# A transformer block chain on one core: first stage in a new order, a deeper second stage, and maxima spread over the partitions by TensorE

**Profile.** The page is one execution under the profiler, slowest core; times in us unless marked ns, Lnnn a source line. Parts: engine busy times, 40 slices in busy tenths (PEclk is TensorE's granted clock), DMA queues, the critical chain, the costliest instruction groups (busy, mean ns, idle before and its releaser), DMA issues.

```text
span 1928.9 us, 41408 instructions
## 1 busy us (share of the span) xinstructions
PE 1556.6 (81%) x14699; PEld 881.5 (46%) x14699; DVE 1324.3 (69%) x2568; ACT 1278.7 (66%) x2677; POOL 1165.6 (60%) x1571
## 2 busy tenths in 40 slices
PE   2789999999999962314688999999999999998863
PEld 1345555555555531103334445555545555544452
DVE  4345666556655633634789999999999999988431
ACT  1366677766677632216578888888888888886453
POOL 0143333432343322836787889999999999987354
PEclk9699999999999965556699999999999999999886
DMA  2000000000000005313333333333333333332100
GB/s 95 1 3 3 3 3 3 3 3 4 3 3 3 3 1 211 128 68 119 112 119 115 116 126 115 105 112 115 110 114 114 110 110 118 97 100 70 31 17 11
DMA packets 85562, 129.95 MB, mean 67 GB/s; under 512 B 21617, under 2 KB 57073, under 8 KB 84849
## 3 DMA queue, kind: packets, MB, share of 16 engines
q1 hardware_dynamic: 85360, 127.31, 20.3%
HBM read 105.25 MB, written 22.02 MB: 66 GB/s over the span
## 4 chain that ended last, share of the span: by engine, by line
PE 21%; POOL 17%; issue 6%; ACT 5%; DVE 4%; DMA 1%; SPq 1%; POOLq 0%; ACTq 0%; DVEq 0%
POOL x_all L2291 5%; POOL dA L2308 4%; PE banks L460 3%; PE banks L1491 3%; PE banks L1565 3%; PE banks L1567 2%; PE banks L1585 2%; POOL hin L2297 2%; POOL rstd L2239 2%; PE banks L1571 1%; DVE mxn L2139 1%; ACT banks L1797 1%; PE banks L1700 1%; PE banks L1538 1%; ACT pT L1923 1%
## 5 line engine op out<-in xcount | busy, mean ns | idle before, releaser
L2081 DVE TENSOR_TENSOR_SCAN banks<-banks,x_all 128x512 f32<-128x512 f32 x256 | 307.0, 1217 | 16.4 <-POOL x_all L2291 7.8
L2291 POOL TENSOR_TENSOR x_all<-bc,ug 128x1024 f32<-128x1024 f32 x128 | 300.8, 2355 | 12.5 <-DVE banks L2081 12.2
L1096 DVE TENSOR_REDUCE mxn<-banks 128x4 bf16<-128x1024 f32 (+1 forms) x192 | 221.7, 1217 | 53.7 <-PE banks L666 52.6
L1181 POOL TENSOR_SCALAR_AFFINE_SELECT bc<-bc 128x512 f32<-128x512 f32 x128 | 81.7, 638 | 279.6 <-ACT bc L959 276.5
L1797 ACT ACTIVATE banks<-step,aneg 128x255 f32<-128x255 f32 x512 | 221.2, 466 | 0.4
L2308 POOL TENSOR_TENSOR dA<-x_all 128x512 f32<-128x512 f32 x128 | 162.3, 1268 | 29.6 <-PE banks L1491 17.5
L2090 DVE TENSOR_TENSOR x_all<-banks,bc 128x512 f32<-128x512 f32 x256 | 170.8, 680 | 12.7 <-POOL dA L2308 5.7
L1923 ACT ACTIVATE pT<-banks 128x1024 f32<-128x1024 f32 x128 | 130.5, 1021 | 64.4 <-PE banks L1571 63.3
L2139 DVE TENSOR_REDUCE mxn<-banks 128x4 bf16<-128x1024 f32 x128 | 153.3, 1219 | 16.9 <-PE banks L1544 15.0
L1491 PE MATMUL banks<-dA,weights 128*128 128x512 f32 x256 | 145.0, 650 | 11.0 <-POOL dA L2308 10.5
L1181 POOL TENSOR_SCALAR_AFFINE_SELECT pT<-pT 128x512 f32<-128x512 f32 x128 | 81.6, 637 | 75.0 <-ACT pT L959 69.8
(11 more groups left out here) (322 smaller groups left out, 4063.8 us busy)
## 6 DMA issues: line engine op xcount, KB each, us to landing
bc<-bc_dram SPq DMA_DIRECT2D x128, 512.0 KB, 4.1
qks<-rows_dram SPq DMA_DIRECT2D x192, 64.0 KB, 2.3
h_dram<-bc SPq DMA_DIRECT2D x16, 384.0 KB, 2.3
hin<-h_dram SPq DMA_DIRECT2D x16, 384.0 KB, 4.6
weights<-in_pack_dram SPq DMA_DIRECT2D x1, 4169.0 KB, 12.7
mask_dram<-biases SPq DMA_DIRECT2D x16, 256.0 KB, 2.6
biases<-mask_dram SPq DMA_DIRECT2D x16, 256.0 KB, 2.8
rows_dram<-hl SPq DMA_DIRECT2D x16, 256.0 KB, 2.2
```

Of the source, the lines that this page charges most:

```text
L1096: done(reduce_(rows[:, :, at:at + n], double(u).rearrange("p j (g s) -> p j g s", g=n), AX_X, ALU.max, negate=True), evac, u)
L1181: nc.gpsimd.affine_select(p, p, [[0, 2], [0, 2], [1, 128]], ALU.is_ge, no_weight, base=0, channel_multiplier=-1).then_inc(masked["ab".inde ...
L2081: nc.vector.tensor_tensor_scan(h, h, bx[:, g % 2, 512 * e:512 * e + 512], 0.0, ALU.mult, ALU.add).then_inc(scan_done, 1)
L2291: gtt(bx[:, g % 2, :].rearrange("p (e n s) -> p e n s", e=2, n=2), bc[:, g % SLOTS, 0:2, :].unsqueeze(1).broadcast_to([128, 2, 2, S]), ug[ ...
```

**Timings so far.**

| quantity | us |
|---|---|
| median of 3 executions | 1933.94 |
| the profiled execution / its span | 1930.57 / 1928.9 |
| TensorE busy in the span | 1556.6 (81%) |
| VectorE, ScalarE, GpSimd busy | 1324.3, 1278.7, 1165.6 |
| first stage, last instruction (last maximum of x) | 736.6 |
| first activation_scale, first to last VectorE instruction | 737.9 to 749.1 |
| second stage, first quantisation to last reduction | 750.4 to 835.2 |
| second activation_scale, from its first reduction | 840.1 to 847.0 |
| block of constants, first to last instruction | 848.3 to 850.2 |
| load of the third stage's first hidden rows | issued at 851.4 |

**Computes.**

```python
def reference(x, ...):
    x = _layernorm(x + _L0_attn_ref(x, ...))     # attention, conv over tokens, attention again with the same keys
    x = _layernorm(x + _L0_xattn_ref(x, ctx, ...))   # cross attention to 64 context tokens
    x = _layernorm(x + _L0_ffn_ref(x, ...))      # fake-quantised gated feed-forward
    x = _layernorm(x + _L1_attn_ref(x, ...))
    x = _layernorm(x + _L1_xattn_ref(x, ctx, mask_1x1xSxS, mask_Bx1x1xS, ...))
    return _layernorm(x + _L1_ffn_ref(x, ...))

def _act_fake_quant(x, clip_factor):             # of x and, later, of the hidden layer h
    scale = sigmoid(clip_factor) * jnp.max(jnp.abs(x)) / 127.0      # one maximum over all batches
    return jnp.clip(round(x / scale), -128, 127) * scale

h = _act_fake_quant(silu(gate) * up, clip_down)
inv_mask = 1.0 - attention_mask * padding_mask   # times -1e9, a bias of the third stage's scores
```

**Patch.** The first stage's lists are reordered on every engine: much of the first attention's pairs and values moves from the batch's own step to the next (b0 to b1), all of the second attention's pairs to b2, and the cross attention's parts one step later too. The maximum of |x| (`amax`) of a batch is taken at b31. In `activation_scale`, TensorE transposes the column of maxima, broadcast over 128 columns, into PSUM and VectorE reduces there, in place of GpSimd's partition_all_reduce. In the second stage quantisation is two batches ahead instead of one, its last operation moves from VectorE to ScalarE, TensorE takes a batch's matrices before the transposition of a later batch, one reduction replaces three, and the masks' scaling moves from GpSimd to ScalarE, three batches late. The block of constants before the third stage goes: its work is done by GpSimd in the second stage and by ScalarE in the second `activation_scale`. Not shown below: ScalarE's list in the first stage and parts of the others.

```diff
+LATE = 3
...
+STEP_A = [("bm5", 2, 6, 2), ("ap4", 1, 0, 2), ("xqkv", 3, 3, 1), ("xT", 0, 4, 1), ("bn", 2, 2, 1), ("ap5", 1, 6, 2),
+          ("bp0", 2, 0, 2), ("bp1", 2, 6, 2), ("kv", 0, 4, 1), ("bp2", 2, 0, 2), ("xt", 4, 5, 1), ("bp3", 2, 2, 2),
...
+          ("accx", 3, 5, 1), ("ap3", 0, 6, 2), ("bm4", 1, 0, 2), ("xT2", 2, 4, 1), ("acca0", 0, 5, 1)]
+STEPS_A = B + 31
...
-                    b0, b1, b2, b3 = (s - lag for lag in range(4))
+                    on(b2, maxima, "b", 5)
+                    on(b1, pairs, "a", 4)
+                    on(b3, cross_projections)
                     on(b0, transpose_x)
+                    on(b2, negmax, "b")
+                    on(b1, pairs, "a", 5)
+                    on(b1, values, "a", 1)
+                    on(b2, pairs, "b", 0)
+                    on(b2, pairs, "b", 1)
                     on(b0, keys_values)
+                    on(b2, pairs, "b", 2)
...
+                    on(b2, outputs, "b", 0)
+                    on(b2, outputs, "b", 1)
+                    on(b1, convolved)
                     on(b0, maxima, "a", 5)
+                    on(b4, cross_project)
+                    on(b2, transpose_outputs, "b")
+                    on(b1, spreads, "s0", "cv", conv_parts, 0, (0, 1))
+                    on(b1, spreads, "s1", "cv", conv_parts, 0, (2, 3))
+                    on(b2, project)
                     on(b0, negmax, "a")
+                    on(b3, cross_pairs, 1)
+                    on(b1, maxima, "b", 0)
+                    on(b1, maxima, "b", 1)
                     on(b0, pairs, "a", 0)
+                    on(b1, maxima, "b", 2)
                     on(b0, pairs, "a", 1)
                     on(b0, pairs, "a", 2)
+                    on(b1, maxima, "b", 3)
+                    on(b3, cross_values)
                     on(b0, pairs, "a", 3)
+                    on(b1, maxima, "b", 4)
+                    on(b2, transpose_x2)
                     on(b0, values, "a", 0)
...
-                    on(b1, maxima, "b", 2)
-                    on(b1, maxima, "b", 3)
-                    on(b1, maxima, "b", 4)
+                    on(b2, maxima, "b", 1)
+                    on(b2, maxima, "b", 2)
+                    on(b2, maxima, "b", 3)
+                    on(b2, maxima, "b", 4)
+                    on(b2, maxima, "b", 5)
+                    on(b3, cross_lows_values)
+                    on(b4, cross_normalise)
                     on(b0, lows_values)
-                    on(b1, maxima, "b", 5)
-                    on(b2, cross_lows_values)
-                    on(b3, cross_normalise)
+                    on(b3, cross_maxima, 0)
+                    on(b31, amax)
+                    on(b3, cross_maxima, 1)
+                    on(b1, normalise, "a", 0)
+                    on(b1, normalise, "a", 1)
                     on(b0, maxima, "a", 0)
                     on(b0, maxima, "a", 1)
                     on(b0, maxima, "a", 2)
                     on(b0, maxima, "a", 3)
                     on(b0, maxima, "a", 4)
+                    on(b2, normalise, "b", 0)
+                    on(b2, normalise, "b", 1)
+                    on(b1, conv_low)
                     on(b0, maxima, "a", 5)
-                    on(b2, cross_maxima, 0)
-                    on(b3, residual, 1, "o3", xb2)
-                    on(b2, cross_maxima, 1)
-                    on(b0, normalise, "a", 0)
-                    on(b0, normalise, "a", 1)
-                    on(b1, normalise, "b", 0)
-                    on(b1, normalise, "b", 1)
-                    on(b3, amax)
-                    on(b0, conv_low)
-                    on(b1, residual, 0, "o1", xb)
-                    on(b0, maxima, "b", 0)
-                    on(b0, maxima, "b", 1)
+                    on(b4, residual, 1, "o3", xb2)
+                    on(b2, residual, 0, "o1", xb)
+                    on(b1, maxima, "b", 0)
...
+                    on(b3, scale, 0)
+                    on(b1, causal, "a", 0)
+                    on(b1, causal, "a", 1)
+                    on(b5, scale, 1)
+                    on(b4, bias1)
+                    on(b1, causal, "a", 2)
+                    on(b1, causal, "a", 3)
+                    on(b1, causal, "a", 4)
+                    on(b2, causal, "b", 0)
+                    on(b2, causal, "b", 1)
+                    on(b2, causal, "b", 2)
+                    on(b2, causal, "b", 3)
+                    on(b1, causal, "a", 5)
+                    on(b2, causal, "b", 4)
+                    on(b1, causal, "a", 6)
+                    on(b1, causal, "a", 7)
+                    on(b2, causal, "b", 5)
+                    on(b2, causal, "b", 6)
+                    on(b2, causal, "b", 7)
...
-                        sp.dma_start(w1[:, 0:N2], pack2).then_inc(pack2_loaded, 16)
+                        sp.dma_start(w1[:, 128:N2], pack2[:, 128:N2]).then_inc(pack2_loaded, 16)
                     else:
                         sp.wait_ge(pack2_loaded, 16)
 
                     settle = own(eng, dve_step)
                     reduce_(ssc[:, 4:5], amax, AX_X, ALU.max).then_inc(w_step, 1)
                     eng.wait_ge(w_step, 2)
+                    settle(reduce_(ssc[:, 5:6], bank((7, 0))[:, 0:128], AX_X, ALU.max))
                     settle(tt(ssc[:, 2 * k:2 * k + 1], ssc[:, 5:6], sig[:, k:k + 1], ALU.mult))
                     nc.vector.reciprocal(ssc[:, 2 * k + 1:2 * k + 2], ssc[:, 2 * k:2 * k + 1])
                     if k == 0:
                     else:
                         ts(dsc[:, :], dsc[:, :], ssc[:, 2:3], None, ALU.mult)
 
-                @block.gpsimd
-                def _(eng):
-                    if k == 0:
+                @block.tensor
+                def _(pe):
+
+
+                    pe.wait_ge(w_step, 1)
+                    nc.tensor.transpose(bank((7, 0))[:, 0:128], ssc[:, 4:5].broadcast_to([128, 128]), ident).then_inc(w_step, 1)
+
+                if k == 0:
+                    @block.gpsimd
+                    def _(eng):
                         for half_ in hst:
                             nc.gpsimd.memset(half_[:, 2, :], 0.0)
-                    eng.wait_ge(w_step, 1)
-                    nc.gpsimd.partition_all_reduce(ssc[:, 5:6], ssc[:, 4:5], 128, ABSMAX).then_inc(w_step, 1)
+                else:
+                    @block.scalar
+                    def _(eng):
+                        act(aneg[:, :], c2("alog"), ACT.Exp).then_inc(act_step, 1)
+                        eng.wait_ge(act_step, 1)
+                        act(aneg[:, :], aneg[:, :], ACT.Identity, scale=-1.0)
             barrier()
 
         activation_scale(amax_x[:, :], 0)
 
                 def quantise(b):
                     k, n = b % 2, b // 2
+                    if n > 0:
+                        eng.wait_ge(hq_ready[k], n)
                     settle(ts(xqf[k][:, :, :], x_all[:, 2 * b:2 * b + 2, :], ssc[:, 1:2], QMAX, ALU.mult, ALU.min))
-                    settle(ts(xqf[k][:, :, :], xqf[k][:, :, :], -QMAX - 1.0, ROUND, ALU.max, ALU.add))
-                    if n > 0:
-                        wait_filled(eng, UB["xT", b - 2][0])
-                    ts(xqb[k], xqf[k][:, :, :], ROUND, None, ALU.subtract).then_inc(hq_ready[k], 1)
+                    ts(xqf[k][:, :, :], xqf[k][:, :, :], -QMAX - 1.0, ROUND, ALU.max, ALU.add).then_inc(xq_rounded[k], 1)
 
                 quantise(0)
+                quantise(1)
                 for b in range(B):
                     k, n = b % 2, b // 2
-                    if b + 1 < B:
-                        quantise(b + 1)
+                    if b + 2 < B:
+                        quantise(b + 2)
                     for t, (_, rows) in enumerate(ITILES):
                         u = UB["gu", b][t]
                         eng.wait_ge(sil_ready[k], 3 * n + t + 1)
                             eng.wait_ge(h_stored[k], 16 * n)
                         done(stt(hst[k][0:rows, t, :], bank(u)[0:rows, 256:512], gsx[0:rows, 3 + t:4 + t],
                                  sil[k][0:rows, t, :], ALU.mult, ALU.mult), evac, u)
-                    for t, (_, rows) in enumerate(ITILES):
-                        wait_evac(eng, UB["gu", b][t])
-                        last = reduce_(amax_h[0:rows, 3 * b + t:3 * b + t + 1], hst[k][0:rows, t, :], AX_X, ALU.max,
-                                       apply_absolute_value=True)
-                    last.then_inc(h_ready[k], 1)
+                    wait_evac(eng, UB["gu", b][2])
+                    reduce_(amax_h[:, b:b + 1], hst[k].rearrange("p t s -> p (t s)"), AX_X, ALU.max,
+                            apply_absolute_value=True).then_inc(h_ready[k], 1)
 
             @block.tensor
             def _(pe):
                     done(last, filled, u)
 
                 transpose(0)
+                transpose(1)
                 for b in range(B):
-                    if b + 1 < B:
-                        transpose(b + 1)
                     wait_evac(pe, UB["xT", b][0])
```

(180 more changed lines are left out.)

131 lines of the change are left out of this document (29 added, 102 removed), and 19 rows, old and new, of the table STEP_A.

**Forecast.** TensorE was taken to limit the first stage, a circle of waits the second. Savings of 7 (first stage), 17 (second stage), 5 (second all-reduce), 3 (constants) and 3 (GpSimd's start) made 35 us: 1898 us, range 1873 to 1918.

**After the run.** Change in run time: -3.6%.

The changed kernel takes 1867.45 us (median of 4, 1866.45 to 1868.76) against 1934.97 us before (median of 4): ratio 0.9638, 95% interval 0.9598 to 0.9678. That is 67.5 us less, outside the predicted range of 1873 to 1918. The profiled executions differ by 64.2 us (spans 1928.9 and 1864.7 us).

| stretch | before, us | after, us | difference |
|---|---|---|---|
| start to the last maximum of x (first stage) | 736.6 | 691.9 | -44.8 |
| to the first quantisation (first scale) | 13.7 | 4.5 | -9.2 |
| to the second scale's first reduction (second stage) | 89.7 | 87.6 | -2.1 |
| to the issue of the third stage's first load | 11.3 | 3.0 | -8.4 |
| to GpSimd's first work on it | 8.1 | 3.0 | -5.1 |

What follows compares the result with a forecast made beforehand.

Steps and rivals of the forecast that it cites:

- 7 us net: First stage: 17 us won by the new order, less 6 for filling and draining and 4 for the maxima.
- The limit of the first stage: First stage: TensorE limits, busy 37.86 of 40 us; a new order wins at most 2.1 us a batch, 34 in all.
- I expect half, 17 us: First stage: the new order wins half of the at most 34 us, so 17 us.
- Filling and draining: First stage: a batch stays in flight a step or two longer, costing an estimated 6 us.
- the late maxima: First stage's end: fifteen reductions of 0.42 us for maxima of x overlap only partly with the last norm, costing 4 us.
- First scale: Between first and second stage: all-reduce starts 9.4 us after GpSimd's last work; transposition and reduction should take about 1 us.
- the two batches that can run early gain little of this: Second stage's start: what follows the shorter first scale waits for DMA, so two early batches gain little.
- 22 us after the loads were issued: Second stage: padding rows let masks begin only at 760.4 us, 22 us after load issue; hidden rows' stores queue behind.
- Second stage: Matrices first breaks a circle of waits: 3.7 us a batch instead of 5.3, end near 818 instead of 835, 17 less.
- The fourteen batches behind the wait: Second stage: from about 762 us, where transfers clear, fourteen batches need 52 us.
- the masks' end: Second stage's end: the last masks take 4 us after the fourteen batches.
- Second scale, block of constants, GpSimd's start: Behind the second stage: second all-reduce 5 us less, constants and barrier 3 less, GpSimd's slow third-stage start 3 less.

**Why the prediction was right in its direction and wrong in its size.**

The main cause of the measured 67.5 us is the new order of the first stage: by the traces that stage ends 44.8 us earlier, where the prediction had put it at 7 us net.

- **The limit of the first stage.** The prediction named TensorE as the limit and took its idle time, 2.1 us a batch, as the most that a new order could win. The limit was right: idle time fell from 2.09 to 0.29 us a batch. The bound was passed by 0.3 us, as a batch became 2.39 us shorter: TensorE's busy time fell as well, by 0.58 us, with the same number of matmuls. That is not explained; with VectorE's reductions halved in the old order its busy time fell too, by 0.22 us.
- **"I expect half, 17 us": this step failed.** It was a discount on the idle time without a row behind it. The new order removed nearly all of it, 1.80 us a batch, and 0.58 us of busy time beside it. A batch takes 37.26 us instead of 39.65: 2.39 us, 38 us over 16 batches. With the old order alone put back into the changed kernel it took 1915.8 us instead of 1867.5, and a batch 39.64 us. That run put back the lists, the bank plan and the place of the maxima of x together; their shares are not known.
- **What the idle time was.** In the old order TensorE waited at about seven places a batch, never more than 0.4 us (61 waits in the nine batches from 200 to 560 us). Halving VectorE's reductions there brought the batch from 39.64 to 38.54 us, though VectorE was busy only 24.5 us of it; in the new order the same edit brought 0.35 us. Moving two of TensorE's units one place later in the old order removed the waits in front of them and left the batch at 39.62 us: most of the waits went to the units behind. That these small waits were shares of one circle through several engines, which only the deeper lag opens by putting a whole step between a result and its use, is consistent with the runs but argued: which of the moved units does it was not tried one by one.
- **Filling and draining: wrong in sign, the second step that failed.** The estimate was 6 us more for the deeper pipeline and 4 for the late maxima. From the first batch's projections to the stage's end, less 16 batches at the steady pace, the kernel before has 702.9 - 634.4 = 68.5 us, the changed one 658.0 - 596.2 = 61.8: 7 us less. The last batch does need longer to leave (119.8 us after its entry instead of 102.3), but the first five intervals between entries are shorter (165.6 us together instead of 204.1), as less of each batch is done in the step of its entry. The late maxima overlapped better than feared: sixteen in 5.28 us, 0.33 each, of which 2.6 lie behind the last norm, which ended at 689.25 us; in the kernel before it was 0.45.
- **First scale: 9 us shorter, most of it given back.** That "the two batches that can run early gain little of this" was right. With the all-reduce put back in the first scale alone, that stretch grew by 9.4 us and the second stage shrank by 7.6; the kernel took 1869.3 us. Third-batch products wait for the first stored rows, and those stores stand behind 8 MB: two loads and a store that begin with the first scale. In all eight traces these products began 24.3 to 28.3 us after the issue of the first of those loads, whenever the stage itself began. The prediction's "22 us after the loads were issued" for the masks' start also counts from that load; the load of the padding rows itself was issued 10.1 us before. The Trainium skill's page "DMA: Bandwidth & Descriptors", section "Queues, rings and completion order", says that each DMA engine consumes the descriptors of a ring in order. The trace fits this: the three stores of 384 KB issued in this stretch took 12.9 us to land in the median, against 2.4 over the whole run.
- **Second stage: 17 us expected with the first scale, 11.4 measured** (103.5 to 92.1 us). That TensorE, by transposing the next batch first and waiting for VectorE's quantisation, held up the batch in hand was a fitting step: with the old second stage put back its stretch grew from 87.6 to 94.8 us. The fourteen batches behind the wait were foreseen well, 52 us expected and 52.7 measured: most took 4.09 us instead of the 3.7 assumed, the last two 2.87. What was mis-sized is their start, 27.5 us after the first stage's end where 25.4 were assumed, and the masks' end. There 4 us were put down, but from VectorE's last reduction to the second scale it is 11.9 us, where it was 4.9 before, so 7 more. GpSimd, ScalarE and the stores hand the last masks to one another, and GpSimd then makes the constants until 782.4 us.
- **Second scale, block of constants, GpSimd's start: 11 us expected, 13.5 measured** (8.4 and 5.1). The Trainium skill's page "GPSIMD Engine Reference", section "Instruction dispatch", says that the first call of a freshly loaded kernel pays about 6 us for loading code, with no instruction of its own in the profile. The kernel before shows gaps of that kind, GpSimd's all-reduce coming 5.8 us after its operand was ready in the second scale, with 9.4 us of nothing before it in the first; that loading code fills them no run here shows, and the 5.8 us belong to a second call.
- **Third stage: not in the sum, 5.5 us longer.** That is less than the 10 us by which this stage varies between traces with the same code. From GpSimd's first product `ug` to the end it took 1039.0 us before and 1045.0 after, and 1041.7 to 1051.8 us in the six traces that share the changed kernel's third stage and the code just ahead of it. What goes with its length is TensorE's granted clock, which falls to its lower level (1.2 of 2.4 GHz) for parts of the stage: its mean from that product to the end is 0.95 of full speed in the three shortest of the eight traces (1037.8 to 1041.7 us, the kernel before among them), 0.94 in the next four, the changed kernel among them, and 0.93 in the longest (1051.8 us). Which is cause and which effect is not shown. GpSimd's `dA` product took 1268 and 1271 ns in the two traces with the second stage of before, and 1294 to 1297 in the six with the new one; over 128 of them 3.5 us. The two groups also differ in where later buffers lie in memory, as the array of maxima has 48 columns in one and 16 in the other. That was not tried.

In sum: 44.8 us came from the first stage where 7 had been predicted net, 11.4 instead of 17 from the first scale and the second stage, 13.5 instead of 11 behind it, and 5.5 were lost in the third stage.

**What to carry to other kernels.**

When the limiting engine waits a little in many places, the sum of its idle time is the prize, and a new order with a deeper lag can take nearly all of it (here 1.80 of 2.09 us a batch, and some busy time beside it); do not halve it without a row that says what will remain. Moving single units in an in-order list at the old lag may only move the wait, as it did here with two of them; shortening an operation of an engine with a third of its time free can still speed the whole. A stage made to start earlier gains little from it where its first stores queue behind loads that start at the same time. A difference of a few microseconds in one trace of a long stage says little when other traces of the same code differ by ten.

**What the runs showed of the hardware.**

- An engine that is idle 15 of 39.6 us sets the pace in part: halving VectorE's reductions from 1.22 to 0.69 us won 1.10 us a batch in the old order, 0.35 in the new one.
- GpSimd's all-reduce over 128 partitions shows as 0.41 us in the trace, but VectorE waited 10.2 us for it in the first scale and 6.2 us in the second. A transposition (0.48 us) and a reduction (0.29 us) do the same.
- In the one trace with an all-reduce shortly before the third stage, GpSimd's first operation there began 8.1 us after the issue of its load (which took 3.2 us to land), with two short memsets in between; in the seven without it, 3.0 to 4.2 us after the issue.
- One GpSimd product, with the same code and shapes, took 1268 to 1271 ns in some kernels and 1294 to 1297 ns in others, each the mean of 128, with no overlap between the groups. The cause is not known.
- The third stage, with the same work in all eight traces, took 1037.8 to 1051.8 us from the same event to the end, and TensorE's mean granted clock over it fell with its length from 0.95 to 0.93.
